# The last tap on ScalarE takes over what position 0 adds to an image's first two rows

## The chip, the cores and the metric

One core of a Trainium2 chip runs the kernel. The metric is device time in microseconds of one execution; for the kernel before it is the median of three.

## The reference

A vision tower of one block. 64 images of 3x96x96 are cut into 36 patches each and projected to 192 channels; a class token stands at position 0, so the sequence has 37 positions. Its row (position 0) is the same for every image. Then h = h + mixer(layernorm(h)), h = h + tree(layernorm(h)). The part that matters here is the start of the mixer:

```python
z = (u @ W_lin.T + b_lin).transpose(0, 2, 1)                  # 576 channels
z = jax.lax.conv_general_dilated(z, conv_w, window_strides=(1,), padding=[(K - 1, K - 1)],
        feature_group_count=z.shape[1], ...)[..., :L] + conv_b[None, :, None]   # K = 3
xs = [z[:, i * d:(i + 1) * d] for i in range(ORDER)]
v = z[:, ORDER * d:] + u.transpose(0, 2, 1)
...
for i in range(ORDER):
    v = v + jax.nn.softmax(xs[i], axis=1) * _fft_conv(h[i][None], v, Bmat[i])
```

The short convolution is causal with three taps: row l gets w2 z[l] + w1 z[l-1] + w0 z[l-2] + b. Of the patch rows of an image (positions 1 to 36), the first gets w1 z[0] and the second w0 z[0] from position 0, and z[0] is one number per channel for all images.

## The kernel before

Everything is float32. The 2304 patch rows are cut into 19 tiles of 126 rows (the last of 36), with the class token as an extra row; four tiles (14 images) make a step, so there are four full steps (0 to 3) and a last one (4) of three tiles, 8 images. The stage in question loops over steps g and over five chunks c of the 576 channels, four of 128 and one of 64; the 64 chunk carries 21 more rows, the scores of the tree, so 85 in all. I call one chunk of one step a unit and number it n = 5g + c; the last step takes its chunks in another order (the 85-row one is unit 21). Its columns are 504 a unit, 505 in step 0 (column 0 is position 0), 288 in step 4.

A unit passes three engines. TensorE projects it into a PSUM bank (`in_project`, L1001). ScalarE's `last_tap` (L592, operation at L600) writes zc = w2 z + b over all its rows. VectorE's `first_taps` (L722) adds w1 times the row before for rows 1 to 35 of each image (L733), then the share of position 0 for the first two rows of each image (L737, shown by the trace at L693, the line of the helper `tt`), and w0 times the row two before (L738). The share of position 0 is `kz`, two columns a chunk: VectorE multiplies it once a chunk in step 0 (L731). `zc_ready` then releases the bank to TensorE (two units later) and the step's rows to the transposes.

The order on every engine is written out by hand, and each engine runs its own list in order; semaphores tie them. Around the units of step g stand, on TensorE: the patch projection of a tile two steps ahead (`embed`, L967, waits for VectorE's addition of an earlier tile), the turning of normalised tokens, and the transposes of step g-1 (`turn_gates` L1015, `turn_v` L1024), where a tile's transposes wait for the exponentials of the tile before it. On VectorE: token addition and statistics, normalising (L719), maxima of the softmax (`maxima`, L743), the v tokens. On ScalarE: the exponentials (`exponentials`, L619) after each maximum, the evacuation of turned tokens (L584), and nine blocks of the convolution matrices (`blocks`, L612, 1184 or 2368 columns) between units 3 and 16. GpSimd scales the gates after the exponentials, and SyncE moves gates and tokens out and back in for the convolution over the sequence, which follows the stage: eight warming matmuls (L951), then 256 matmuls (L1092).

Of the kernel before, what the change touches and what calls it, by code (L numbers as in the profile page):

```python
# [24 lines left out]
ALU = mybir.AluOpType  # L25
ACT = mybir.ActivationFunctionType
# [4 lines left out]
PATCHES = (SIDE // PATCH) ** 2  # L31
# [40 lines left out]
def build(nc, xT, wproj, posb, wlinA, wlinB, convw, woutA, woutB, woutT, filt, fpar, lags, ident, wffi, wffo, out):  # L72
    ctx = ExitStack()
    with ctx:
        def sb(name, shape):
            return ctx.enter_context(nc.sbuf_tensor(name, shape, F32))
# [12 lines left out]
        wlinB_sb = sb("wlinB_sb", [128, ZC + NODES])  # L89
        convw_sb = sb("convw_sb", [128, len(ZCH), 6])  # L90
        kz = sb("kz", [128, len(ZCH), 2])

        woutA_sb = sb("woutA_sb", [128, D + NODES])
        woutB_sb = sb("woutB_sb", [128, D + NODES])
# [335 lines left out]
        def z_bank(n):  # L430
            return bank[4 + n % 2] if n < THREE else bank[(0, 5, 4)[(n - THREE) % 3]]
# [144 lines left out]
        def _(act):  # L576
# [15 lines left out]
            def last_tap(g, c):  # L592
                n = len(ZCH) * g + c
                ch, (cols, _) = order(g, c), columns(g)
                m = projected(ch)
                act.wait_ge(z_ready, n + 1)
                if g >= 2 and c == 0:

                    act.wait_ge(v_ready, STEPS[g - 1][0])
                nc.scalar.activation(zc[0:m, g % 2, ch, cols], z_bank(n)[0:m, cols], ACT.Identity,  # L600
                                     bias=convw_sb[0:m, ch, 3:4], scale=convw_sb[0:m, ch, 2:3]).then_inc(tap2_ready, 1)

            def blocks(n):

# [86 lines left out]
        def _(dve):  # L691
            def tt(o, a, b, op):
                return nc.vector.tensor_tensor(o, a, b, op)  # L693
# [28 lines left out]
            def first_taps(g, c):  # L722
# [6 lines left out]
                if g == 0:  # L729

                    tt(kz[0:m, ch, :], convw_sb[0:m, ch, 4:6], z_bank(n)[0:m, 0:1].broadcast_to([m, 2]),  # L731
                       ALU.mult).then_inc(kz_ready, 1)
                nc.vector.scalar_tensor_tensor(dst[:, :, 1:], src[:, :, 0:PATCHES - 1], convw_sb[0:m, ch, 1:2],  # L733
                                               dst[:, :, 1:], ALU.mult, ALU.add).then_inc(tap1_ready, 1)
                dve.wait_ge(tap1_ready, n + 1)
                dve.wait_ge(kz_ready, min(n + 1, len(ZCH)))
                tt(dst[:, :, 0:2], dst[:, :, 0:2], kz[0:m, ch, :].unsqueeze(1).broadcast_to([m, imgs, 2]), ALU.add)  # L737
                nc.vector.scalar_tensor_tensor(dst[:, :, 2:], src[:, :, 0:PATCHES - 2], convw_sb[0:m, ch, 0:1],  # L738
                                               dst[:, :, 2:], ALU.mult, ALU.add).then_inc(zc_ready, 1)

# [489 lines left out]
```

## Time and profile before

| what | us |
|---|---|
| median of 3 runs | 199.84 |
| lowest and highest | 199.43, 290.71 |
| the profiled execution | 199.29 |
| its span, first to last instruction | 197.5 |

The highest of the three lies far from the other two and plays no part in what follows. The rows further down come from the profiled execution. Its times count from the first instruction of the span; a timeline row gives the start, the duration from first start to last end, and with x2 or more it holds that many operations in a row. "Idle before" names what the engine waited for. Operations of one engine overlap a little, so what one occupies is read from start to start.

### The profile page before, as it was taken

What the parts mean: (1) busy time and instruction counts of PE and PEld (TensorE: products, weight loads), DVE (VectorE), ACT (ScalarE), POOL (GpSimd) and SP (SyncE); (2) the same over time, 40 slices, a digit from 0 to 9 for tenths busy, and PEclk for the clock granted to TensorE, in tenths of its full rate; (3) what the DMA queues carried; (4) which work ended last, traced back from release to release, by engine and by line L of the source; (5) the groups of instructions that cost most, each with busy time, mean ns of one, the idle gap of its engine ahead of it and who ended that gap; (6) DMA issues with size and microseconds to landing.
All of it is one profiled execution on the core that took longest, in us unless ns stands there. A gap on an engine that the chain in (4) does not pass through costs nothing.

```text
span 197.5 us, 2899 instructions
## 1 busy us (share of the span) xinstructions
PE 172.5 (87%) x914; PEld 135.2 (68%) x914; DVE 134.3 (68%) x416; ACT 73.9 (37%) x199; POOL 49.4 (25%) x76
## 2 busy tenths in 40 slices
PE   7599969999999999989775799999999698783874
PEld 2499938766778677544564539999997687673663
DVE  4274516874888598689998571399775498879521
ACT  2100022259756965675746310000000888620120
POOL 7502020002014342462455712000000053223000
PEclk9999999999999999999999759999999999999555
DMA  6999579887730537086488888300000000014123
GB/s 193 332 390 400 196 179 212 151 186 189 236 112 12 185 83 184 7 226 187 120 237 246 231 279 188 93 0 0 3 0 0 0 2 3 0 43 124 39 81 97
DMA packets 18565, 26.89 MB, mean 136 GB/s; under 512 B 4564, under 2 KB 13252, under 8 KB 18217
## 3 DMA queue, kind: packets, MB, share of 16 engines
q1 hardware_dynamic: 17750, 24.59, 44.1%
q0 software_dynamic: 656, 1.73, 3.2%
q10 hardware_dynamic: 144, 0.39, 0.7%
q8 instruction: 7, 0.11, 0.2%
q14 instruction: 8, 0.07, 0.1%
HBM read 19.39 MB, written 7.31 MB: 135 GB/s over the span
## 4 chain that ended last, share of the span: by engine, by line
PE 65%; DVE 15%; ACT 9%; issue 4%; DMA 3%; SPq 1%; POOL 1%; DVEq 0%; ACTq 0%; POOLq 0%
PE bank L967 16%; PE bank L1092 16%; PE bank L1001 12%; PE bank L1143 4%; PE bank L951 4%; ACT zc L661 4%; DMA xbuf<-in_xT 3%; DVE zc L733 3%; PE bank L1121 2%; DVE h L693 2%; DVE nmax L743 2%; DVE zc L738 2%; PE bank L1132 2%; PE bank L1122 2%; PE bank L1015 2%
## 5 line engine op out<-in xcount | busy, mean ns | idle before, releaser
L1092 PEld LDWEIGHTS bank<-VG,toep_sb 111*111 111x111 f32 x256 | 31.1, 178 | 1.4 <-issue 0.4
L1092 PE MATMUL bank<-VG,toep_sb 111*111 111x128 f32 (+1 forms) x256 | 32.0, 289 | 0.0
L661 ACT COPY zc<-bank 64x144 f32<-64x144 f32 (+1 forms) x54 | 14.2, 263 | 40.5 <-PE bank L1110 39.3
L550 POOL TENSOR_SCALAR stage<-stage,rsum 127x192 f32<-127x192 f32 x24 | 18.1, 768 | 35.1 <-DVE rsum L755 35.1
L1001 PE MATMUL bank<-uTA,wlinA_sb 128*128 128x504 f32 (+5 forms) x50 | 23.8, 557 | 1.2 <-ACT uTB L585 0.7
L600 ACT ACTIVATE zc<-bank,convw_sb 128x504 f32<-128x504 f32 (+5 forms) x25 | 18.1, 734 | 15.4 <-PE bank L1001 15.4
L1001 PE MATMUL bank<-uTB,wlinB_sb 128*128 128x504 f32 (+5 forms) x50 | 23.4, 549 | 0.0
L733 DVE SCALAR_TENSOR_TENSOR zc<-bank,convw_sb,zc 128x490 f32<-128x490 f32 (+3 forms) x25 | 16.9, 675 | 7.5 <-ACT zc L600 7.5
L967 PE MATMUL bank<-wproj_sb,VG 128*127 128x192 f32 x120 | 21.0, 327 | 0.5 <-DVE h L693 0.4
L967 PE MATMUL bank<-wproj_sb,xbuf 128*127 128x192 f32 x108 | 19.5, 330 | 2.0 <-DMA wproj_sb<-in_wproj 1.3
L967 PEld LDWEIGHTS bank<-wproj_sb,VG 128*127 128x127 f32 x120 | 19.6, 189 | 2.2 <-issue 2.2
L967 PEld LDWEIGHTS bank<-wproj_sb,xbuf 128*127 128x127 f32 x108 | 17.6, 190 | 4.3 <-issue 1.7
L693 DVE TENSOR_TENSOR h<-bank,h 127x192 f32<-127x192 f32 (+1 forms) x29 | 11.7, 411 | 12.9 <-PE bank L1143 7.6
L693 DVE TENSOR_TENSOR zc<-bank,VG 111x512 f32<-111x512 f32 x16 | 11.0, 687 | 11.1 <-DMA VG<-gate_rows 7.6
L619 ACT ACTIVATE stage<-bank,nmax 127x192 f32<-127x192 f32 x28 | 11.5, 418 | 13.9 <-DVE nmax L743 13.9
L738 DVE SCALAR_TENSOR_TENSOR zc<-bank,convw_sb,zc 128x476 f32<-128x476 f32 (+3 forms) x25 | 16.6, 662 | 0.0
L1001 PEld LDWEIGHTS bank<-uTB,wlinB_sb 128*128 128x128 f32 (+1 forms) x50 | 9.1, 182 | 10.2 <-issue 9.6
L569 POOL TENSOR_SCALAR vareps<-mv 127x2 f32<-127x2 f32 (+1 forms) x10 | 2.2, 224 | 51.6 <-DVE mv L709 51.6
L707 DVE BATCH_NORM_STATS2 stats<-h 127x6 f32<-127x192 f32 x38 | 13.6, 357 | 0.7
L1121 PE MATMUL bank<-woutA_sb,zc 128*127 128x213 f32 x38 | 10.5, 359 | 3.9 <-ACT zc L661 2.8
L1143 PE MATMUL bank<-wffo_sb,xbuf 128*127 128x192 f32 x38 | 11.5, 459 | 2.5 <-ACT xbuf L675 1.9
L1015 PE MATMUL bank<-ident_sb,zc 128*127 128x128 f32 x57 | 9.1, 279 | 4.4 <-ACT stage L619 2.4
(100 smaller groups left out, 264.9 us busy)
## 6 DMA issues: line engine op xcount, KB each, us to landing
VG<-in_xT SPq DMA_DIRECT2D x10, 381.0 KB, 8.7
token_rows<-stage SPq DMA_DIRECT2D x6, 567.0 KB
VG<-token_rows SPq DMA_DIRECT2D x18, 189.0 KB
xbuf<-in_xT SPq DMA_DIRECT2D x8, 381.0 KB, 16.4
toep_sb<-filter_rows SPq DMA_DIRECT2D x3, 660.8 KB
out_rows<-h SPq DMA_DIRECT2D x9, 189.0 KB
toep_sb<-filter_rows SPq DMA_DIRECT2D x3, 327.8 KB
strip_sb<-filter_rows SPq DMA_DIRECT2D x3, 327.8 KB
```

The source lines that it names most:

```text
L550: ins = nc.gpsimd.tensor_scalar(s, s, rsum[:, t, i:i + 1], None, ALU.mult)
L600: nc.scalar.activation(zc[0:m, g % 2, ch, cols], z_bank(n)[0:m, cols], ACT.Identity, bias=convw_sb[0:m, ch, 3:4], scale=convw_sb[0:m, ch, ...
L661: nc.scalar.copy(to, src[:, g, :, 1:]).then_inc(vT_copied, 1)
L693: return nc.vector.tensor_tensor(o, a, b, op)
L707: nc.vector.bn_stats(stats[:, t % 2], h[:, t]).then_inc(st_sem, 1)
L733: nc.vector.scalar_tensor_tensor(dst[:, :, 1:], src[:, :, 0:PATCHES - 1], convw_sb[0:m, ch, 1:2], dst[:, :, 1:], ALU.mult, ALU.add).then_i ...
L738: nc.vector.scalar_tensor_tensor(dst[:, :, 2:], src[:, :, 0:PATCHES - 2], convw_sb[0:m, ch, 0:1], dst[:, :, 2:], ALU.mult, ALU.add).then_i ...
L967: ins = mm(tok_bank(t)[0:ROWS, 0:D], images(t)[:, c * ROWS:(c + 1) * ROWS], wproj_sb[:, c, :], start=(c == 0), stop=(c == KCH - 1))
L1001: ins = mm(z_bank(n)[0:m, cols], w[0:rows, c0:c0 + m], src[0:rows, g % 2, cols], start=a, stop=not a)
L1092: ins = mm(y_block(n)[:, :, j:j + wide], toep[i][:, d, :], V3[:, :, d:d + wide], start=True, stop=True)
L1121: mm(dst, vTA[s % 2][:, cols], woutA_sb[:, :], start=True, stop=False)
L1143: ins = mm(f_bank(p)[0:ROWS, m * D:(m + 1) * D], coefT[:, g % 2, (2 * k + m) * ROWS:(2 * k + m + 1) * ROWS], wffo_sb[:, :], start=True, st ...
```

## The change

In step 0 nothing moves, except that VectorE also computes `kbias` = `kz` + the bias, two columns a chunk. From step 1 on VectorE leaves out its addition of `kz`. Instead ScalarE's last tap is cut in pieces: one operation for the first row of all images (14 or 8 columns, 36 apart) with the first column of `kbias` as its bias, one for the second row with the second column, and one for the rest (34 rows of each image) with the bias as before. In the chunk of 85 rows the 21 score rows get the first two positions in an operation of their own, with the plain bias. ScalarE waits once more, for all ten products and sums of step 0; the last piece signals as the one operation did.

```diff
--- before.py
+++ after.py
@@ -89,6 +89,8 @@
         wlinB_sb = sb("wlinB_sb", [128, ZC + NODES])
         convw_sb = sb("convw_sb", [128, len(ZCH), 6])
         kz = sb("kz", [128, len(ZCH), 2])
+
+        kbias = sb("kbias", [128, len(ZCH), 2])
 
         woutA_sb = sb("woutA_sb", [128, D + NODES])
         woutB_sb = sb("woutB_sb", [128, D + NODES])
@@ -597,8 +599,21 @@
                 if g >= 2 and c == 0:
 
                     act.wait_ge(v_ready, STEPS[g - 1][0])
-                nc.scalar.activation(zc[0:m, g % 2, ch, cols], z_bank(n)[0:m, cols], ACT.Identity,
-                                     bias=convw_sb[0:m, ch, 3:4], scale=convw_sb[0:m, ch, 2:3]).then_inc(tap2_ready, 1)
+                def tap(rows, dst, src, bias):
+                    return nc.scalar.activation(dst[rows], src[rows], ACT.Identity, bias=bias[rows], scale=convw_sb[rows, ch, 2:3])
+
+                if g == 0:
+                    tap(slice(0, m), zc[:, 0, ch, cols], z_bank(n)[:, cols], convw_sb[:, ch, 3:4]).then_inc(tap2_ready, 1)
+                    return
+                dst, src = (a[:, cols].rearrange("p (b l) -> p b l", l=PATCHES) for a in (zc[:, g % 2, ch], z_bank(n)))
+
+                k = ZCH[ch][1]
+                act.wait_ge(kz_ready, 2 * len(ZCH))
+                for l in range(2):
+                    tap(slice(0, k), dst[:, :, l], src[:, :, l], kbias[:, ch, l:l + 1])
+                if m > k:
+                    tap(slice(k, m), dst[:, :, 0:2], src[:, :, 0:2], convw_sb[:, ch, 3:4])
+                tap(slice(0, m), dst[:, :, 2:], src[:, :, 2:], convw_sb[:, ch, 3:4]).then_inc(tap2_ready, 1)
 
             def blocks(n):
 
@@ -730,11 +745,14 @@
 
                     tt(kz[0:m, ch, :], convw_sb[0:m, ch, 4:6], z_bank(n)[0:m, 0:1].broadcast_to([m, 2]),
                        ALU.mult).then_inc(kz_ready, 1)
+                    dve.wait_ge(kz_ready, 2 * n + 1)
+                    tt(kbias[0:m, ch, :], kz[0:m, ch, :], convw_sb[0:m, ch, 3:4].broadcast_to([m, 2]),
+                       ALU.add).then_inc(kz_ready, 1)
                 nc.vector.scalar_tensor_tensor(dst[:, :, 1:], src[:, :, 0:PATCHES - 1], convw_sb[0:m, ch, 1:2],
                                                dst[:, :, 1:], ALU.mult, ALU.add).then_inc(tap1_ready, 1)
                 dve.wait_ge(tap1_ready, n + 1)
-                dve.wait_ge(kz_ready, min(n + 1, len(ZCH)))
-                tt(dst[:, :, 0:2], dst[:, :, 0:2], kz[0:m, ch, :].unsqueeze(1).broadcast_to([m, imgs, 2]), ALU.add)
+                if g == 0:
+                    tt(dst[:, :, 0:2], dst[:, :, 0:2], kz[0:m, ch, :].unsqueeze(1).broadcast_to([m, imgs, 2]), ALU.add)
                 nc.vector.scalar_tensor_tensor(dst[:, :, 2:], src[:, :, 0:PATCHES - 2], convw_sb[0:m, ch, 0:1],
                                                dst[:, :, 2:], ALU.mult, ALU.add).then_inc(zc_ready, 1)
```

On ScalarE, from unit 5 through the exponentials to unit 7 (step 1; bank is the PSUM bank, toep_sb the convolution matrices, uTA and uTB the turned tokens), before:

```order
L612 ACTIVATE toep_sb<-toep_sb,lags_sb 111x64x37
L600 ACTIVATE zc<-bank,convw_sb 128x504
L612 ACTIVATE toep_sb<-toep_sb,lags_sb 111x64x37
L600 ACTIVATE zc<-bank,convw_sb 128x504
L612 ACTIVATE toep_sb<-toep_sb,lags_sb 111x32x37
L619 ACTIVATE stage,esum<-bank,nmax 127x3x64 x2
L600 ACTIVATE zc<-bank,convw_sb 128x504
L584 COPY uTA<-bank 128x253
L585 COPY uTB<-bank 64x253
L619 ACTIVATE stage,esum<-bank,nmax 127x3x64 x2
```

and with the change:

```order
L627 ACTIVATE toep_sb<-toep_sb,lags_sb 111x64x37
L603 ACTIVATE zc<-bank,kbias,convw_sb 128x14 x2
L603 ACTIVATE zc<-bank,convw_sb 128x14x34
L627 ACTIVATE toep_sb<-toep_sb,lags_sb 111x64x37
L603 ACTIVATE zc<-bank,kbias,convw_sb 128x14 x2
L603 ACTIVATE zc<-bank,convw_sb 128x14x34
L627 ACTIVATE toep_sb<-toep_sb,lags_sb 111x32x37
L634 ACTIVATE stage,esum<-bank,nmax 127x3x64 x2
L603 ACTIVATE zc<-bank,kbias,convw_sb 128x14 x2
L603 ACTIVATE zc<-bank,convw_sb 128x14x34
L586 COPY uTA<-bank 128x253
L587 COPY uTB<-bank 64x253
```

Each last tap of 504 columns has become two of 14 columns and one of 14x34, in the same place between its neighbours.

On VectorE, units 5 and 6 and what stands behind them (h is the token tile, nmax the maxima), before:

```order
L733 SCALAR_TENSOR_TENSOR zc<-bank,convw_sb,zc 128x14x35
L693 TENSOR_TENSOR zc<-zc,kz 128x14x2
L738 SCALAR_TENSOR_TENSOR zc<-bank,convw_sb,zc 128x14x34
L693 TENSOR_TENSOR h<-bank,pos_sb 127x192
L707 BN_STATS stats<-h 127x6
L709 BN_AGGR mv<-stats 127x2
L733 SCALAR_TENSOR_TENSOR zc<-bank,convw_sb,zc 128x14x35
L693 TENSOR_TENSOR zc<-zc,kz 128x14x2
L738 SCALAR_TENSOR_TENSOR zc<-bank,convw_sb,zc 128x14x34
L719 TENSOR_SCALAR u<-h,mv,rstd 127x192 x2
L743 TENSOR_REDUCE nmax<-bank 127x2
L749 COPY scores<-bank 127x21
```

and with the change:

```order
L751 SCALAR_TENSOR_TENSOR zc<-bank,convw_sb,zc 128x14x35
L756 SCALAR_TENSOR_TENSOR zc<-bank,convw_sb,zc 128x14x34
L708 TENSOR_TENSOR h<-bank,pos_sb 127x192
L722 BN_STATS stats<-h 127x6
L724 BN_AGGR mv<-stats 127x2
L751 SCALAR_TENSOR_TENSOR zc<-bank,convw_sb,zc 128x14x35
L756 SCALAR_TENSOR_TENSOR zc<-bank,convw_sb,zc 128x14x34
L734 TENSOR_SCALAR u<-h,mv,rstd 127x192 x2
L761 TENSOR_REDUCE nmax<-bank 127x2
L767 COPY scores<-bank 127x21
```

The 14x2 addition between the two taps is gone; nothing else has moved.

## Rows read from the trace of the kernel before

**Rows 1.** The page, busy time (share of the span) xinstructions by engine.

```profile
PE 172.5 (87%) x914; PEld 135.2 (68%) x914; DVE 134.3 (68%) x416; ACT 73.9 (37%) x199; POOL 49.4 (25%) x76
```

**Rows 2.** The page, chain that ended last, shares of the span by engine.

```profile
PE 65%; DVE 15%; ACT 9%; issue 4%; DMA 3%; SPq 1%; POOL 1%; DVEq 0%; ACTq 0%; POOLq 0%
```

**Rows 3.** Busy us by engine in three stretches, granted clock as PEclk.

```profile
core 0: us, PE busy (x) PEld busy (x) DVE busy (x) ACT busy (x) POOL busy (x), PEclk, DMA share, GB/s
50.00:80.00 30.00, 29.87 (x155) 22.71 (x154) 24.48 (x75) 19.94 (x46) 8.79 (x12) 1.00 0.44 129
...
87.00:108.30 21.30, 16.12 (x84) 11.12 (x82) 20.69 (x69) 12.51 (x44) 11.11 (x15) 1.00 0.72 199
108.30:118.80 10.50, 9.15 (x27) 5.24 (x28) 6.58 (x20) 2.88 (x14) 5.05 (x7) 0.67 0.85 256
```

**Rows 4.** Chain of waits in order of time: start us, us, what.

```profile
86.15 0.74 DVE zc L733
...
112.61 6.20 PE bank L951 x8
...
118.80 31.83 PE bank L1092 x256
```

**Rows 5.** ScalarE's timeline: start, us, operation, [idle before <-releaser].

```profile
48.04 0.76 ACT L600 ACTIVATE zc<-bank,convw_sb 128x504 f32<-128x504 f32 x1
...
54.37 0.42 ACT L619 ACTIVATE stage<-bank,nmax 127x192 f32<-127x192 f32 x1 [1.50 <-DVE nmax L743]
...
55.18 0.77 ACT L600 ACTIVATE zc<-bank,convw_sb 128x504 f32<-128x504 f32 x1
...
58.70 0.42 ACT L619 ACTIVATE stage<-bank,nmax 127x192 f32<-127x192 f32 x1 [2.23 <-DVE nmax L743]
...
64.55 0.77 ACT L600 ACTIVATE zc<-bank,convw_sb 85x504 f32<-85x504 f32 x1 [0.39 <-PE bank L1001]
...
69.88 0.77 ACT L600 ACTIVATE zc<-bank,convw_sb 128x504 f32<-128x504 f32 x1 [0.30 <-PE bank L1001]
```

**Rows 6.** VectorE's timeline, units 5, 7 and 20.

```profile
49.59 0.19 DVE L693 TENSOR_TENSOR zc<-zc,kz 128x28 f32<-128x28 f32 x1
49.70 0.71 DVE L738 SCALAR_TENSOR_TENSOR zc<-bank,convw_sb,zc 128x476 f32<-128x476 f32 x1
50.32 0.35 DVE L693 TENSOR_TENSOR h<-bank,pos_sb 127x192 f32<-127x192 f32 x1
...
55.98 0.73 DVE L733 SCALAR_TENSOR_TENSOR zc<-bank,convw_sb,zc 128x490 f32<-128x490 f32 x1 [0.42 <-ACT zc L600]
...
98.16 0.48 DVE L733 SCALAR_TENSOR_TENSOR zc<-bank,convw_sb,zc 128x280 f32<-128x280 f32 x1
```

**Rows 7.** TensorE's timeline.

```profile
50.81 2.19 PE L967 MATMUL bank<-wproj_sb,VG 128*127 128x192 f32 x12
...
54.97 0.50 PE L1015 MATMUL bank<-ident_sb,zc 128*127 128x128 f32 x3
...
59.60 0.83 PE L1015 MATMUL bank<-ident_sb,zc 128*127 128x128 f32 x6
...
86.00 1.08 PE L1001 MATMUL bank<-uTA,wlinA_sb 128*128 128x504 f32 x2 [0.51 <-DVE zc L738]
```

**Rows 8.** ScalarE by form: busy us, mean ns of one, idle before.

```profile
L600 ACT ACTIVATE zc<-bank,convw_sb 128x504 f32<-128x504 f32 x12 | 9.1, 769 | 1.7 <-PE bank L1001 1.7
...
L661 ACT COPY zc<-bank 64x144 f32<-64x144 f32 x30 | 8.3, 276 | 39.9 <-PE bank L1110 39.3
...
L600 ACT ACTIVATE zc<-bank,convw_sb 128x288 f32<-128x288 f32 x4 | 2.4, 594 | 2.7 <-PE bank L1001 2.7
```

**Rows 9.** ScalarE's timeline, operations of one kind in a row.

```profile
97.11 1.06 ACT L600 ACTIVATE zc<-bank,convw_sb 128x288 f32<-128x288 f32 x2
...
156.88 1.18 ACT L661 COPY zc<-bank 64x144 f32<-64x144 f32 x4 [0.56 <-PE bank L1110]
```

**Rows 10.** VectorE's timeline, last kernel product of step 0.

```profile
45.95 0.15 DVE L693 TENSOR_TENSOR kz<-convw_sb,bank 64x2 f32<-64x2 f32 x1 [1.75 <-ACT zc L600]
46.02 0.71 DVE L733 SCALAR_TENSOR_TENSOR zc<-bank,convw_sb,zc 64x490 f32<-64x490 f32 x1
```

## The prediction

> **What bounds the kernel now.** I read four views in this order. The page first: TensorE is busy 87% of the span, VectorE 68%, ScalarE only 37% [rows 1]; by that alone ScalarE has room. Then the chain of work that ended last: TensorE holds 65% of it, VectorE 15%, ScalarE 9% [rows 2]. Shares over a whole span hide stages, so the third view cuts the part that the change touches into stretches [rows 3]: from 50 to 80 us TensorE is busy 29.87 us of 30; from 87 to 108.3 us VectorE is busy 20.69 of 21.3 us and TensorE 16.12. After that the chain is TensorE's alone: eight 512-column matmuls from 112.61 us, then 256 convolution matmuls from 118.80 us, without a gap [rows 4]. Whatever the end of the conv stage gains or loses by 108 us is therefore passed on one to one.
>
> The fourth view is the timeline, for what is tight inside the stretches. A unit (one chunk of one step; unit n = 5g + c) goes TensorE projection, ScalarE last tap, VectorE first taps. Units 0 to 4 are step 0; 5 to 24 are changed. In steps 1 to 3 there is a ring beside TensorE: VectorE's taps, then its maximum, ScalarE's two exponentials, ScalarE's next last tap, VectorE's next taps. At 54.37 us the first exponential starts on the maximum, at 55.18 the last tap follows it with no idle time, and VectorE's taps start at 55.98 after idling 0.42 for it [rows 5, 6]. So the length of ScalarE's work is in the ring, for all its low share. The ring takes 54.37 to 58.70 us, 4.33 us, TensorE's own round takes 4.63 us (its token transposes begin at 54.97 and 59.60) [rows 5, 7]. Its slack is 0.3 us.
>
> **The change part by part.** *VectorE loses* an addition of 128x28 in 20 units. It shows as 0.19 us, but operations overlap: it starts at 49.59 and the next at 49.70, so 0.11 us is what a unit gives back [rows 6]. 20 times that is 2.1 us, four fifths of it for 504-wide units; in the 16-wide ones of the last step I take 0.09.
>
> *ScalarE gains* two operations of 14 columns a unit (three where the chunk carries the 21 score rows: units 9, 14, 19 and 21), and its main one shrinks from 504 to 476 columns. No such short one is in the trace, so I bound it. Last taps of 504 and 288 columns take 769 and 594 ns: 0.81 ns a column and 361 ns at zero columns [rows 8], so about 372 ns for 14. Two of 288 in a row take 1.06 us in all, so the second starts 0.47 us after the first, 0.12 before its end [rows 9]. Allowing 0.10 to 0.12 of overlap, a short one occupies ScalarE for 0.25 to 0.27 us. That is the central value: same function, same two per-partition operands, same banks. From above: the 64x144 copies of the later stage, which read a bank in pieces with a stride, do not overlap: four take 1.18 us at 276 ns each, so one starts every 0.30 us [rows 8, 9]. If a strided source is the reason, the new operations cost up to 0.39 each. From below, those copies have fewer operands and take 276 ns for 144 columns; at 14 columns and the slope above that is 276 - 105 = 0.17 us, the floor. So a unit adds 2 x 0.26 - 0.02 = 0.50 us on ScalarE, a score unit 0.77; the bounds for a unit are 2 x 0.17 - 0.02 = 0.32 and 2 x 0.39 + 0.12 - 0.02 = 0.9 (the main operation's own overlap lost too).
>
> The Trainium skill, "ScalarE: Activation LUTs", section "What ACT_TABLE_LOAD costs", prices an activation at 186 ns plus 0.833 ns a column, 93 ns for each pointer operand and 93 ns of overlap; for 504 columns that estimate is 792 ns, a little above the row's 769. By its figures a short one would occupy about 291 ns, an estimate, a unit 0.56 us, and the end would be 0.7 us later than in the sum below.
>
> *Step 0* gets five additions of 128x2 behind a wait for the product. The product occupies 0.07 us (the last at 45.95, the next operation at 46.02) and lasts 0.15 [rows 10]; waiting out its end and adding makes about 0.2 us a unit. VectorE idles before each of these units (1.75 us before the last) while TensorE runs on, so I cost it at nothing; if that cover were gone it would be 5 x 0.2 = 1.0 us.
>
> *The new wait* on the ten increments: the last product of step 0 is at 45.95 us, its addition would be done some 0.3 us later, and ScalarE's unit 5 starts at 48.04 [rows 5, 10]. The wait is met 1.8 us before, and costs nothing.
>
> *The sum.* I carry a delay (new minus old) from unit to unit, each at the old start time. Each unit adds 0.50 ahead of VectorE and returns 0.10 behind it; where an engine was waiting for another, the larger delay counts.
> Unit 5: ScalarE comes straight out of a table-building block, so VectorE starts 0.50 late and leaves 0.40 late. The token addition at 50.32 is behind it, and TensorE already waits for it: its tile starts at 50.81 [rows 6, 7]. TensorE is 0.40 late.
> Unit 6 follows without a gap on ScalarE: VectorE 1.0 late, 0.9 behind it. Unit 7 (through the exponentials): 1.4, then 1.3. Unit 8: 1.8, then 1.7. The gates' transposes of a step's last tile wait for exponentials that end 1.3 late, so TensorE is 1.0 late from 60 us.
> Unit 9: ScalarE was waiting 0.39 us for TensorE [rows 5], which absorbs some of it; it starts 1.2 late, is 0.77 longer, VectorE leaves 1.9 late. Unit 10 is behind two blocks with no gap: 2.5, then 2.4; the next token addition makes TensorE 2.4 late.
> Unit 11 absorbs 0.35 (ScalarE had 0.30 idle [rows 5] and VectorE was the later one by 0.1): 2.5, then 2.4. Unit 12: 2.9, then 2.8. Unit 13 absorbs 0.3: 3.0, then 2.9. From here the old chain itself runs this way: exponentials, unit 14's last tap, a block, unit 15's last tap, VectorE at 86.15 [rows 4]. Unit 14 adds 0.77, unit 15 0.50: VectorE starts unit 15 4.15 us late.
> From there VectorE is the bound, and each removed addition is a gain: nine or ten of about 0.10 give 0.95 back. Two units pay again, where ScalarE is now the last: units 18 and 20 had about 0.4 of lead (for unit 20 its two taps start at 97.11 and VectorE at 98.16 [rows 6, 9]), 0.1 and 0.15.
> End of the stage: 4.15 - 0.95 + 0.25 = 3.4 us late. The profiled execution took 199.29 us (span 197.5 and 1.8 around it), so 202.7 by its own time; it lies 0.55 below the median of 199.84. I forecast on the median: **203.2 us**.
>
> **The rivals.**
> *1. Strided operations do not overlap.* The later copies speak for it [rows 9]; against it, that the last tap itself keeps its overlap in every row. If one of the three in a unit loses its 0.12, a unit adds about 0.63 instead of 0.50; in the eleven units (5 to 15) that are in the line this is 1.4 to 1.5 more: 204.7 us, over 2% slower.
> *2. ScalarE's additions are partly absorbed.* For it: TensorE's round exceeds the ring by 0.3 us and ScalarE waits for TensorE before units 9 and 11 [rows 5]. If a short operation occupies 0.17 us, a unit adds 0.32: 11 x 0.18 = 2.0 less on the way, and the ring's slack, used once more, takes 0.3: 3.4 - 2.0 - 0.3 = 1.1, so 200.9 us.
> *3. It is as fast or faster.* One mechanism: the ring never leads, and only VectorE's stretch from 87 us counts. Its place is units 15 to 24, its price 10 x 0.10 = 1.0 us less: 198.8 us. It needs a unit to add under 0.10 + 0.30 = 0.40 us (what it returns and the ring's slack), and what comes out of the blocks to be absorbed as well. Against: ScalarE comes to units 5 and 7 without idle time [rows 5]. More than the removed 2.1 us cannot be gained, so faster by 2% (4 us) is out of reach.
> *4. The clock.* TensorE will pause about 1.3 us before the tile at 70 us and for 1.7 at 86 (it pauses 0.51 there now [rows 7]). The granted clock is 1.00 through 108.3 us, and 0.67 over 108.3 to 118.8 [rows 3], behind a stretch in which TensorE rested often. If the new pauses bring it down to 0.5 (1.2 GHz) for 4 us or so of the stage that TensorE bounds, some 2 to 4 us come on top: 206.5.
>
> **How the numbers follow.** Forecast 0.50 (own range 202.2 to 204.4), rival 1 0.22, rival 2 0.18, rival 3 0.05, rival 4 0.05. Two per cent, about what a measurement of this kernel can tell from no change, is 4.0 us: the border is 203.84. About a quarter of the forecast's own chance lies above it (0.13); with rivals 1 and 4 slower has 0.40. Faster 0.01, the rest, 0.59, within. The range leaves out rival 3 and the low part of rival 2 (below 200.4), and rival 4 and the top of rival 1 (above 205.6, where a unit adds about 0.7).
>
> **What would show it.** In the new trace: each short last tap starting 0.25 to 0.27 us after the one before (rival 1: 0.37 to 0.39); the time from one exponential to the next in a step up from 4.33 to about 4.7 us; unit 15 of VectorE near 90.3 instead of 86.15; VectorE's stretch of ten units from there about 0.7 us shorter; the 512-column matmuls starting near 116.0 instead of 112.61, with the same 6.2 us; everything behind them equally long. It is wrong if unit 15 starts under 88 us (rival 2 or 3), or if the granted clock is under 1.00 before 108 us (rival 4).

## The result and the profile after

Median 204.56 us of 4 runs (203.51 to 205.42) against 199.93 us of 4 (199.43 to 290.71, that one as before out of line). The ratio is 1.024, with a 95% interval of 1.017 to 1.031: 3.4 to 6.2 us slower; whether the loss is over 2% (4.0 us) the times don't settle. A ratio in this text compares the means of fast runs alone, those within 1.5% of the fastest of their kernel, while a median is over all runs, so where many runs of one kernel stand against few of another, the ratio can lie up to 1.3% above that of the medians. The forecast was 203.2 with a range of 200.4 to 205.6. The profiled execution took 205.12 us, its span 203.3, 5.8 more than before.

The page of the changed kernel, busy times and then the chain's shares by engine:

```profile
PE 174.4 (86%) x914; PEld 135.4 (67%) x914; DVE 133.0 (65%) x401; ACT 84.7 (42%) x243; POOL 49.4 (24%) x76
```

```profile
PE 49%; ACT 21%; DVE 17%; issue 6%; DMA 4%; SPq 1%; POOL 1%; DVEq 0%; ACTq 0%; POOLq 0%
```

ScalarE is busy 10.8 us more than in [rows 1], VectorE 1.3 less, and in the chain ScalarE has gone from 9% to 21%, TensorE from 65% to 49% [rows 2]. The stretches that answer roughly to [rows 3] (busy us by engine, PEclk the granted clock; the first holds 161 matmuls, the one in [rows 3] 155):

```profile
core 0: us, PE busy (x) PEld busy (x) DVE busy (x) ACT busy (x) POOL busy (x), PEclk, DMA share, GB/s
52.40:86.60 34.20, 32.18 (x161) 23.75 (x161) 25.34 (x71) 24.17 (x63) 8.90 (x13) 1.00 0.35 99
92.50:114.30 21.80, 16.90 (x83) 11.38 (x82) 20.48 (x60) 17.81 (x65) 11.43 (x16) 1.00 0.74 187
114.30:124.80 10.50, 9.17 (x25) 5.12 (x26) 6.53 (x22) 3.10 (x14) 4.71 (x7) 0.67 0.91 261
```

From step 1 to step 3 TensorE, which rested 0.13 us in 30 before, rests 2.0 in 34; ScalarE is busy 71% of that stretch instead of 66%. In the last third VectorE's own share is unchanged, but ScalarE's went from 12.5 of 21.3 to 17.8 of 21.8.

ScalarE's timeline, to set beside [rows 5] (start, duration to the last end, operation):

```profile
57.16 0.42 ACT L634 ACTIVATE stage<-bank,nmax 127x192 f32<-127x192 f32 x1 [1.39 <-DVE nmax L761]
...
57.97 0.63 ACT L603 ACTIVATE zc<-bank,kbias,convw_sb 128x14 f32<-128x14 f32 x2
58.47 0.76 ACT L603 ACTIVATE zc<-bank,convw_sb 128x476 f32<-128x476 f32 x1
...
61.88 0.42 ACT L634 ACTIVATE stage<-bank,nmax 127x192 f32<-127x192 f32 x1 [2.15 <-DVE nmax L761]
...
67.62 0.62 ACT L603 ACTIVATE zc<-bank,kbias,convw_sb 64x14 f32<-64x14 f32 x2
68.26 1.13 ACT L603 ACTIVATE zc<-bank,convw_sb 21x28 f32<-21x28 f32 x2
69.29 2.50 ACT L627 ACTIVATE toep_sb<-toep_sb,lags_sb 111x1184 f32<-111x1184 f32 x2
```

The ring, first exponential to first exponential, is now 61.88 - 57.16 = 4.72 us; it was 4.33. The two short pieces start at 57.97, the main one at 58.47: 0.25 us each. In the score unit the pieces start at 67.62, (67.87), 68.26 and 68.64: the third starts 0.39 behind the second, and the main one (which ends at 69.39, 0.75 after its start) 0.38 behind the third.

By form (busy us, mean ns of one), to set beside [rows 8]:

```profile
L603 ACT ACTIVATE zc<-bank,convw_sb 128x476 f32<-128x476 f32 x12 | 9.0, 751 | 0.0
...
L603 ACT ACTIVATE zc<-bank,kbias,convw_sb 128x14 f32<-128x14 f32 x24 | 7.5, 371 | 0.1
...
L603 ACT ACTIVATE zc<-bank,kbias,convw_sb 64x14 f32<-64x14 f32 x6 | 1.9, 378 | 0.0
...
L603 ACT ACTIVATE zc<-bank,convw_sb 21x28 f32<-21x28 f32 x3 | 1.1, 369 | 0.0
```

A short operation lasts 371 ns; 372 had been worked out. TensorE's timeline, beside [rows 7] and the last of [rows 4]:

```profile
27.94 1.80 PE L1019 MATMUL bank<-uTA,wlinA_sb 128*128 128x505 f32 x2 [0.72 <-ACT uTB L587]
29.54 1.89 PE L1019 MATMUL bank<-uTB,wlinB_sb 128*128 128x505 f32 x2
...
53.13 2.19 PE L985 MATMUL bank<-wproj_sb,VG 128*127 128x192 f32 x12 [0.24 <-DVE h L708]
...
62.93 0.57 PE L1033 MATMUL bank<-ident_sb,zc 128*127 128x128 f32 x3 [0.40 <-ACT stage L634]
...
74.85 2.19 PE L985 MATMUL bank<-wproj_sb,xbuf 128*127 128x192 f32 x12 [1.38 <-DVE h L708]
...
91.82 1.08 PE L1019 MATMUL bank<-uTA,wlinA_sb 128*128 128x504 f32 x2 [1.88 <-DVE zc L756]
...
118.72 6.21 PE L969 MATMUL bank<-wproj_sb 128*128 128x512 f32 x8
124.83 0.45 PE L1110 MATMUL bank<-VG,toep_sb 111*111 111x128 f32 x2
```

TensorE waits where it did not: 0.24 us at 53.13 and 1.38 at 74.85 for the token additions, 0.40 at 62.93 for the exponentials, 1.88 at 91.82 for unit 14's taps (0.51 before). The same view of the kernel before has the warming matmuls here:

```profile
112.53 6.27 PE L951 MATMUL bank<-wproj_sb 128*128 128x512 f32 x8
118.64 7.56 PE L1092 MATMUL bank<-VG,toep_sb 111*111 111x128 f32 x59
```

They start at 118.72, 6.2 us later than that, with the same 6.1 us to the convolution.

**What of the 6.2 us is the change.** The first two rows show something else: unit 0's projection, of 505 columns, takes 3.3 us from 27.94 on (31.22 is where the next matmuls start), 1.5 more than before (27.47 to 29.27). That is before any operation that the change touches, and TensorE's granted clock from 28.0 to 31.5 us is 0.53 (near 1.2 of 2.4 GHz), where it was 1.00 before:

```profile
28.00:31.50 3.50, 3.50 (x5) 1.52 (x6) 0.00 (x0) 0.03 (x1) 0.00 (x0) 0.53 0.85 182
```

So I measure inside the stage from here on: from VectorE's first tap of unit 5 to that of unit 15, and from there to unit 22 or 24. These are the rows for 5 and 15 of the kernel before, then unit 5 of the changed one (its unit 15, at 92.55, is shown with experiment 6):

```profile
48.83 0.73 DVE L733 SCALAR_TENSOR_TENSOR zc<-bank,convw_sb,zc 128x490 f32<-128x490 f32 x1 [1.25 <-ACT zc L600]
...
86.15 0.73 DVE L733 SCALAR_TENSOR_TENSOR zc<-bank,convw_sb,zc 128x490 f32<-128x490 f32 x1 [0.17 <-ACT zc L600]
```

```profile
51.24 0.73 DVE L751 SCALAR_TENSOR_TENSOR zc<-bank,convw_sb,zc 128x490 f32<-128x490 f32 x1 [1.54 <-ACT zc L603]
```

Two profiles of the kernel before and three of the changed one give these stretches:

| kernel | start of unit 5 | 5 to 15 | 15 to 22 | 15 to 24 | clock 28 to 31.5 us | span |
|---|---|---|---|---|---|---|
| before | 48.83 | 37.32 | 15.93 | 20.91 | 1.00 | 197.5 |
| before, second profile | 48.93 | 37.32 | 15.93 | 22.34 | 1.00 | 198.1 |
| changed | 51.24 | 41.31 | 15.90 | 20.72 | 0.53 | 203.3 |
| changed, second | 50.58 | 41.26 | 15.88 | 21.66 | 1.00 | 203.8 |
| changed, third | 49.31 | 41.31 | 15.91 | 20.72 | 1.00 | 200.1 |

Up to unit 22 the stretches repeat within 0.05 us, although the spans differ by 3.7. The change costs 4.0 us from unit 5 to 15, gives back 0.2 by unit 24, and makes unit 5 itself 0.5 late (third changed profile against the second of before: 49.31 - 27.66 and 48.93 - 27.80 from the projection of unit 0, 21.65 and 21.13). `drop_add` and `late_steps` below, whose unit 5 is as before, have 21.13 too; only the first profile of the kernel before has 21.36, by which it would be 0.3. Sum: 0.5 + 4.0 - 0.2 = 4.3 us, which is 2.1% and inside the interval. The first profile of the changed kernel has 1.9 us more before unit 5 from the clock and the loads at the start, and 0.4 us less behind the stage: 4.3 + 1.9 - 0.4 = 5.8, its whole difference.

### The profile page after: what moved, and what is told of

It reads as the page before. It is cut to its first block, busy times and chain, and to the rows that moved or that the text cites. A ratio compares the mean times of both kernels' runs of the same rounds, so it can differ in the third digit from the quotient of the medians.

```text
span 203.3 us, 2920 instructions
## 1 busy us (share of the span) xinstructions
PE 174.4 (86%) x914; PEld 135.4 (67%) x914; DVE 133.0 (65%) x401; ACT 84.7 (42%) x243; POOL 49.4 (24%) x76
## 4 chain that ended last, share of the span: by engine, by line
PE 49%; ACT 21%; DVE 17%; issue 6%; DMA 4%; SPq 1%; POOL 1%; DVEq 0%; ACTq 0%; POOLq 0%
PE bank L1110 16%; PE bank L985 9%; ACT zc L603 7%; PE bank L1019 7%; ACT stage L634 4%; DVE zc L751 4%; ACT zc L676 4%; PE bank L969 4%; PE bank L1161 4%; DMA xbuf<-in_xT 4%; DVE nmax L761 3%; ACT toep_sb L627 2%; DVE zc L756 2%; DVE h L708 2%; PE bank L1139 2%
## 5 line engine op out<-in xcount | busy, mean ns | idle before, releaser
L1019 PE MATMUL bank<-uTA,wlinA_sb 128*128 128x504 f32 (+5 forms) x50 | 24.6, 573 | 2.6 <-DVE zc L756 1.9
L603 ACT ACTIVATE zc<-bank,convw_sb 128x476 f32<-128x476 f32 (+7 forms) x29 | 19.5, 672 | 13.0 <-PE bank L1019 12.8
L1019 PE MATMUL bank<-uTB,wlinB_sb 128*128 128x504 f32 (+5 forms) x50 | 24.3, 567 | 0.0
L603 ACT ACTIVATE zc<-bank,kbias,convw_sb 128x14 f32<-128x14 f32 (+3 forms) x40 | 12.4, 370 | 1.1 <-PE bank L1019 1.0
```

Source lines behind the costliest of these rows:

```text
L603: return nc.scalar.activation(dst[rows], src[rows], ACT.Identity, bias=bias[rows], scale=convw_sb[rows, ch, 2:3])
L1019: ins = mm(z_bank(n)[0:m, cols], w[0:rows, c0:c0 + m], src[0:rows, g % 2, cols], start=a, stop=not a)
```

## The experiments

Experiments 2 and 8 start from the kernel before, 3 to 7, 9 and 10 from the changed one; `...` in a diff marks what is left out.

**1. The same two kernels again.** The changed kernel a second and a third time, and the one before a second time.

> The changed kernel once more. In its first profile the stage ended 6.2 us late, and 2.2 us of that stood there before any changed operation: TensorE started step 0 0.47 us late and its granted clock was 0.53 from 28.0 to 31.5 us. Theory A (the clock there is chance, the change costs about 4): some executions have 1.00 there, such a one spans about 201.5 us, and the median ratio is between 1.018 and 1.025. Rival B (the low clock belongs to the changed program): every profile of it shows 0.5 near 28 to 31 us and a span of 203 to 204, while the kernel before never does.

> The changed kernel, profiled a third time. Unit 5 to 15 41.3 us and 15 to 22 15.9. Theory A: the clock from 28 to 31.5 us is 1.00 or about 0.5, by chance, and the stretch up to unit 5 is 1.5 to 2 us shorter in the first case; rival B: it is about 0.5 again.

> The kernel before, profiled once more, as the control for the stretches used so far. If they measure the kernel and not the execution: unit 5 to 15 on VectorE 37.32 us and 15 to 22 15.93, each within 0.03, whatever the span is. The granted clock between 24 and 36 us and behind 104 us may differ from the first profile if its fall there is chance (theory A); rival B says that it is 1.00 from 28 to 31.5 us in every execution of this kernel.

The second, timed against 17 runs of the kernel before: 203.81 us (203.27 to 205.65, 6 runs), before 200.05 (196.27 to 202.79); ratio 1.031, interval 1.023 to 1.038. The third took 201.9 in its one run, the kernel before 199.94 and 199.9. The stretches are in the table.

Theory A missed in part: it expected a span near 201.5 us where the clock is 1.00 at 28 us, and a ratio of at most 1.025. The second profile has the 1.00 and spans 203.8. Against the third it begins unit 0 1.3 us later, takes 0.9 more from unit 15 to 24 (its clock is 0.82 from 108 to 112 us and 0.50 from 112 to 118, the third's 1.00 and 0.72), and 1.5 more behind the start of the convolution. The interval of 1.023 to 1.038 also leaves out the 2.1% of the stretches, but two other counts side with them. The medians of all executions are 204.01 us (11) and 199.88 (49, without the one out of line), 4.1 apart. Executions with the same mean granted clock of 0.954 took 203.27 and 203.29 us with the change and 198.19 to 199.81 before (seven, median 198.6), 4.7 apart.

Clock rows of the kernel before in its second profile (stretch, length, then busy us; the clock is the third number from the end):

```profile
28.00:31.50 3.50, 3.50 (x16) 2.57 (x16) 0.86 (x3) 0.77 (x1) 0.00 (x0) 1.00 0.82 189
...
104.00:108.00 4.00, 3.69 (x12) 3.02 (x12) 2.47 (x10) 1.36 (x5) 2.37 (x4) 0.57 0.88 250
```

It keeps 1.00 at 28 us but has 0.57 from 104 to 108 us, where its first profile had 1.00 until past 108; that is the 1.4 us by which its stretch 15 to 24 is longer. Of fourteen profiles of this study three have a clock of 0.53 to 0.57 from 28.0 to 31.5 us (the first of the changed kernel, `kbias_only` and `picked_merged` below) and the rest 1.00. Rival B in its strong form is out, since the changed program also runs without the fall. All three are among the ten profiles with the extra sums in step 0, and none among the four without. But the fall lies ahead of the first operation that differs, and four are too few to say that those never have it there.

**2. The gain alone.** VectorE's addition is left out from step 1 on and ScalarE's tap stays whole, so this kernel leaves out position 0's share there.

```diff
-                dve.wait_ge(kz_ready, min(n + 1, len(ZCH)))
-                tt(dst[:, :, 0:2], dst[:, :, 0:2], kz[0:m, ch, :]...)
+                if g == 0:
+                    dve.wait_ge(kz_ready, n + 1)
+                    tt(dst[:, :, 0:2], dst[:, :, 0:2], kz[0:m, ch, :]...)
```

> Leaves out what position 0 adds to an image's first two rows from step 1 on: VectorE's addition is gone and ScalarE's last tap is whole, as before. It measures the gain alone. Theory A (VectorE leads only from unit 15 on): 0.7 to 1.3 us less than before, about 199.0, and the second taps of unit 15 to the end of the stage nearly all of it. Rival C (the additions are also in the ring of the middle steps): up to 2.1 us less, 197.8.

197.54 us against 200.05 (12 and 17 runs), ratio 0.994, interval 0.989 to 1.000. Unit 5 to 15 37.07 us (0.25 less), 15 to 24 20.05 (0.86 less): 1.1 us in all, four fifths of it behind unit 15, as theory A has it; 0.31 of that is the addition of unit 15 alone, which occupied VectorE from 86.92 to 87.23 us in the kernel before instead of the usual 0.1. VectorE waits for ScalarE before units 5 to 10 and 12 to 15, and most of what an addition gives there goes into that wait. With everything else in place, leaving out the additions wins 1.1 us, about half of 20 x 0.1; a form of this change that cost ScalarE nothing would win that.

**3. The cost alone.** ScalarE's tap in its pieces with the plain bias, VectorE's addition kept.

```diff
-                    tap(slice(0, k), dst[:, :, l], src[:, :, l], kbias[:, ch, l:l + 1])
+                    tap(slice(0, k), dst[:, :, l], src[:, :, l], convw_sb[:, ch, 3:4])
...
-                if g == 0:
-                    tt(dst[:, :, 0:2], ...)
+                tt(dst[:, :, 0:2], ...)
```

> ScalarE's last tap is cut as in the change, with the plain bias in every piece, and VectorE keeps its addition: the cost alone. Theory A (each short operation of 0.25 us lies in one line from unit 5 to 15): 5 to 6 us more than before, 205 to 206, being the change's 4 and the 1 to 2 us that the additions give back. Rival D (the change's loss comes from something else, the extra wait or step 0): no more than the change itself, 204.

206.43 us (204.67 to 208.51, 4 runs) against 200.05, ratio 1.040, interval 1.028 to 1.051. Unit 5 to 15 41.85 us, 4.5 more than before; 15 to 24 21.37, 0.5 more. With unit 5's own 0.5 that is 5.5 us: theory A. Rival D falls, since this kernel has the extra wait and sums as the change has and is 1.2 us slower. Cost 5.5, and the changed kernel's 4.3: the additions give back 1.2.

**4. One short operation instead of two or three.** It has 28 columns and the plain bias, and VectorE's addition is kept.

```diff
-                for l in range(2):
-                    tap(slice(0, k), dst[:, :, l], ...)
-                if m > k:
-                    tap(slice(k, m), dst[:, :, 0:2], ...)
+                tap(slice(0, m), dst[:, :, 0:2], src[:, :, 0:2], convw_sb[:, ch, 3:4])
...
-                if g == 0:
-                    tt(dst[:, :, 0:2], ...)
+                tt(dst[:, :, 0:2], ...)
```

> The last tap of units 5 to 24 is cut into one operation of 28 columns (first two rows, plain bias) and one of 476; VectorE keeps its addition. One short operation instead of two (three in score units). Read from VectorE's start of unit 5 to its start of unit 15, which is 37.32 us before, 41.31 with the change, 41.85 with all pieces and the addition kept. Theory A (every short operation costs its occupancy in one line, about 0.25 us): unit 5's own delay 0.25, and 37.32 + 10 x 0.26 less what the waits for TensorE absorb (0.6) = 39.3. Rival F (a threshold: the ring's slack of 0.3 us hides one short operation altogether): 38.0 or less, since only the units behind blocks still count.

202.06 us in its one run. Unit 5 to 15 is 38.91 us: 1.6 more than before, where ten operations of 0.25 are 2.5. The second piece (and the third in units 9 and 14) costs 41.85 - 38.91 = 2.9. So neither expectation is exact. The table counts from unit 5 how much later than in the kernel before VectorE starts each unit (us); the last line is the walk of the forecast.

| kernel | 6 | 8 | 9 | 10 | 11 | 12 | 13 | 14 | 15 |
|---|---|---|---|---|---|---|---|---|---|
| one short operation | 0.24 | 0.73 | 0.63 | 0.86 | 0.86 | 1.11 | 1.12 | 1.36 | 1.59 |
| all pieces, addition kept | 0.47 | 1.44 | 1.92 | 2.40 | 2.39 | 2.89 | 3.07 | 4.05 | 4.53 |
| changed | 0.48 | 1.26 | 1.66 | 2.13 | 2.10 | 2.53 | 2.61 | 3.51 | 3.99 |
| forecast | 0.5 | 1.3 | 1.5 | 2.0 | 2.0 | 2.4 | 2.5 | 3.2 | 3.65 |

With one short operation the delay grows by 0.25 a unit and does not grow at units 9, 11 and 13: a third is absorbed. With all pieces unit 11 still absorbs its whole 0.5, and unit 13 0.3. So the second short operation is partly absorbed too: of the 2.9 us the third ones make 1.05 (experiment 9), and the ten second ones 1.9 instead of 2.5. The absorbing units are those before which ScalarE had waited for TensorE (0.39, 0.30 and 0.19 us in the kernel before).

ScalarE's ring in this kernel (x2 in the middle row is the short operation and the main one):

```profile
54.57 0.42 ACT L631 ACTIVATE stage<-bank,nmax 127x192 f32<-127x192 f32 x1 [1.49 <-DVE nmax L757]
...
55.38 1.02 ACT L603 ACTIVATE zc<-bank,convw_sb 128x28 f32<-128x28 f32 x2
...
59.14 0.42 ACT L631 ACTIVATE stage<-bank,nmax 127x192 f32<-127x192 f32 x1 [2.24 <-DVE nmax L757]
```

59.14 - 54.57 = 4.57 us, 0.24 more than before and just under TensorE's round of 4.63. With two pieces the ring is 4.72 even after VectorE's 0.1 is returned, and longer than that round. TensorE's waits fit this: here it has none before 0.53 us at 71.23, in the changed kernel 0.24 at 53.13 and 0.40 at 62.93. That the slack of 0.3 us in [rows 5, 7] is used up by one operation is read from these, not tested apart.

**5. Early units only.** The change in units 5 to 14 (`folded(n)` is `5 <= n < 15`; other units keep the whole tap and the addition).

> The change only in steps 1 and 2, units 5 to 14. Theory A: from unit 5 to unit 15 as with the change less unit 15's own 0.5, so 40.8 us on VectorE (37.32 before); from unit 15 to 24 as before, 20.9; about 4.0 us over before in all, 204. Rival E (late units carry part of the loss): clearly less than 4.

202.16 us (200.80 to 204.74, 4 runs) against 199.82, ratio 1.013, interval 1.006 to 1.019. Unit 5 to 15 40.82 us, 15 to 22 15.83 (15.93 before). The stretch is as expected to 0.02; the time is 1.8 us under the expectation, in a measurement whose runs lie 4 us apart.

**6. Late units only.** The change in units 15 to 24.

> The change only in steps 3 and 4, units 15 to 24; units 5 to 14 as before. Theory A: unit 15 starts on VectorE 0.5 us late, then the nine removed additions give 0.95 back and units 18 and 20 take 0.25, so 0.1 to 0.4 us less than before or equal, 199.6. Rival E (the late units cost as much as the early ones): 1 us or more slower, 201.

200.51 us (198.49 to 202.27, 6 runs) against 200.05; ratio 1.015, interval 1.007 to 1.023. The medians differ by 0.2% only, so the times don't settle it; the trace puts the change itself at 0.3 us. Unit 5 to 15 is 37.81 us (the 0.5 of unit 15), 15 to 22 15.90, 15 to 24 20.71 (20.91 before): 0.3 us slower at unit 24. Theory A had 0.1 to 0.4 gained. The rows in which VectorE waits for ScalarE:

```profile
87.45 0.73 DVE L754 SCALAR_TENSOR_TENSOR zc<-bank,convw_sb,zc 128x490 f32<-128x490 f32 x1 [0.65 <-ACT zc L606]
...
99.58 0.51 DVE L754 SCALAR_TENSOR_TENSOR zc<-bank,convw_sb,zc 128x280 f32<-128x280 f32 x1 [0.67 <-ACT zc L606]
```

Unit 20 waits 0.67 us where 0.15 had been put down, and takes back what the removed additions gave. The changed kernel has the same row, and ScalarE's timeline shows why:

```profile
92.55 0.73 DVE L751 SCALAR_TENSOR_TENSOR zc<-bank,convw_sb,zc 128x490 f32<-128x490 f32 x1 [0.74 <-ACT zc L603]
...
104.68 0.51 DVE L751 SCALAR_TENSOR_TENSOR zc<-bank,convw_sb,zc 128x280 f32<-128x280 f32 x1 [0.67 <-ACT zc L603]
```

```profile
96.73 0.37 ACT L586 COPY uTA<-bank 128x253 f32<-128x253 f32 x1 [1.69 <-PE bank L1002]
...
98.06 0.62 ACT L603 ACTIVATE zc<-bank,kbias,convw_sb 128x14 f32<-128x14 f32 x2
...
99.49 0.44 ACT L634 ACTIVATE stage<-bank,nmax 127x192 f32<-127x192 f32 x1
...
100.30 0.65 ACT L603 ACTIVATE zc<-bank,kbias,convw_sb 64x14 f32<-64x14 f32 x2
...
101.99 0.40 ACT L634 ACTIVATE stage<-bank,nmax 127x192 f32<-127x192 f32 x1
...
103.57 0.61 ACT L603 ACTIVATE zc<-bank,kbias,convw_sb 128x8 f32<-128x8 f32 x2
104.06 0.59 ACT L603 ACTIVATE zc<-bank,convw_sb 128x272 f32<-128x272 f32 x1
104.52 0.62 ACT L603 ACTIVATE zc<-bank,kbias,convw_sb 64x8 f32<-64x8 f32 x2
```

The exponentials that answer to those at 101.99, in the kernel before:

```profile
95.51 0.42 ACT L619 ACTIVATE stage<-bank,nmax 127x192 f32<-127x192 f32 x1 [0.44 <-DVE nmax L743]
```

From 96.73 to 104.65 us ScalarE has no idle time: the late exponentials at 99.49 follow unit 18's pieces, unit 19 (a score unit) takes 1.7 us, and the exponentials at 101.99 start behind it; in the kernel before they started after 0.44 us of idle, on the maximum. ScalarE had become the bound of this stretch, not the one of a single unit.

**7. Step 0's part only.** The five sums of `kz` and the bias, used by nobody.

> Only step 0's extra: five sums of kz and bias on VectorE, used by nobody; taps and additions as before. Theory A (hidden while TensorE runs on): from unit 5 on everything equal to before (unit 5 to 15 37.3 us, 5 to 24 58.2), and from unit 0's first taps to unit 5's 18.3 us, 0.2 less than before's 18.48 because only unit 0's own start moves. Rival G (TensorE waits for them): 0.2 to 1.0 us longer before unit 5.

Unit 5 to 15 37.32 us, 15 to 22 15.94: nothing behind step 0. From unit 0's first tap to unit 5's 18.14 us, less than the 18.25 to 18.48 of the kernel before, since only unit 0's start moves. From unit 15 to 24 it takes 22.10, where 20.9 was expected, with the granted clock down to 0.86 from 104 to 108 us and 0.72 from 108 to 112. Its one run took 202.11 us, and its clock from 28.0 to 31.5 us is low as well:

```profile
28.00:31.50 3.50, 3.34 (x4) 1.36 (x5) 0.00 (x0) 0.10 (x1) 0.00 (x0) 0.55 0.63 137
```

A control without that is `late_steps`, which has the sums and a clock of 1.00 there: from the projection of unit 0 to unit 5 it takes 21.13 us, as the kernel before in its second profile.

**8. The addition on GpSimd.** If ScalarE and VectorE are in the ring, the work could leave both. In steps 1 to 3 GpSimd adds the shares of a whole step in two operations, behind the step's last tap; TensorE's transposes wait for them. Step 4 stays as before.

```diff
+            def add_first(g):
+                cols, imgs = columns(g)
+                pool.wait_ge(zc_ready, len(ZCH) * (g + 1))
+                for a, b, m in ((0, len(ZCH) - 1, 128), (len(ZCH) - 1, len(ZCH), ZCH[-1][1])):
+                    dst = zc[0:m, g % 2, a:b, 1:cols.stop].rearrange("p c (b l) -> p c b l", l=PATCHES)[:, :, :, 0:2]
+                    nc.gpsimd.tensor_tensor(dst, dst, kz[0:m, a:b, :]..., ALU.add).then_inc(first_ready, 1)
```

> The kernel before, but in steps 1 to 3 GpSimd adds kz for a whole step at once (two operations, behind the step's last second tap and before its transposes), instead of VectorE in each unit; step 4 as before. ScalarE's last tap stays whole. Theory A (the ring may be shortened, never lengthened): unit 5 to 15 as with the addition dropped, 37.07 us; unit 15 to 20 11.5 instead of 12.0; 0.5 to 0.9 us less than before, 199.2. Rival H (the transposes wait for GpSimd behind its scaling, or the two engines get in each other's way): TensorE waits for GpSimd at the turn of a step, 0 to 2 us more than before.

204.39 us (203.80 to 206.04, 6 runs) against 199.82, ratio 1.028, interval 1.022 to 1.034. It is rival H, and beyond its 0 to 2 us: unit 5 to 15 takes 40.02 us, 2.7 more than before, and 15 to 24 22.60, 1.7 more. Unit 5 to 7 is 7.04 us, as with the addition dropped, but 11 to 12 takes 6.6 us instead of 4.3. GpSimd's timeline at the turn from step 1, and TensorE's transposes that wait for it:

```profile
67.71 1.51 POOL L551 TENSOR_SCALAR stage<-stage,rsum 127x192 f32<-127x192 f32 x2 [3.65 <-DVE rsum L769]
69.19 0.23 POOL L532 TENSOR_SCALAR vareps<-mv 127x4 f32<-127x4 f32 x1
69.50 1.04 POOL L535 TENSOR_TENSOR rstd<-vareps,neghalf 127x4 f32<-127x4 f32 x1
70.53 1.52 POOL L551 TENSOR_SCALAR stage<-stage,rsum 127x192 f32<-127x192 f32 x2
72.01 0.58 POOL L559 TENSOR_TENSOR zc<-zc,kz 128x112 f32<-128x112 f32 x2
```

```profile
72.69 0.57 PE L1031 MATMUL bank<-ident_sb,zc 128*127 128x128 f32 x3 [2.19 <-issue]
```

The addition itself is cheap (two operations, 0.58 us), but stands behind the scaling of the last tiles and a reciprocal root, and is done at 72.59; the transposes start at 72.69 after 2.2 us of idle. The profile names no releaser there ("issue"); that it is GpSimd follows from the program's wait and the 0.1 us between the two.

**9. The score unit's third operation.** Two short operations over all 85 partitions, and none for the score rows by themselves; `kz` and `kbias` are computed for these rows too (0 and the bias).

```diff
-                    tap(slice(0, k), dst[:, :, l], src[:, :, l], kbias[:, ch, l:l + 1])
-                if m > k:
-                    tap(slice(k, m), dst[:, :, 0:2], src[:, :, 0:2], convw_sb[:, ch, 3:4])
+                    tap(slice(0, m), dst[:, :, l], src[:, :, l], kbias[:, ch, l:l + 1])
```

> The change, but in the chunk of 85 rows the two short operations cover all 85 partitions (kz and kbias are computed for the 21 score rows too, where they are 0 and the bias), so the third short operation goes. In the changed kernel's trace a score unit's pieces start 0.25, 0.39 and 0.38 us after one another instead of 0.25: where the partitions change from one operation to the next, the overlap is gone. Theory A (a score unit costs 1.0 for that reason and 0.5 without it): unit 5 to 15 on VectorE 40.2 to 40.5 us instead of 41.3, unit 15 to 24 0.4 us less than the 20.72 of the change, because unit 20 waits only 0.2. In all 1.3 us less than the changed kernel, 202.7. Rival I (the third operation costs its 0.25 like the others): 0.5 us less up to unit 15, nothing behind it.

203.10 us (202.42 to 204.28, 4 runs) against 199.74, ratio 1.027, interval 1.019 to 1.035. Unit 5 to 15 40.26 us instead of 41.31, 15 to 22 15.39 instead of 15.90: 1.6 us less than the changed kernel up to unit 22, more than the expected 1.3. From 15 to 24 it takes 21.30, not the 0.4 less than 20.72 that was expected, with a granted clock of 0.57 from 108 to 112 us, where the changed kernel had 1.00; so the last two units can't be compared. The pieces of unit 9:

```profile
66.17 0.62 ACT L603 ACTIVATE zc<-bank,kbias,convw_sb 85x14 f32<-85x14 f32 x2
66.68 0.74 ACT L603 ACTIVATE zc<-bank,convw_sb 85x476 f32<-85x476 f32 x1
67.32 2.51 ACT L624 ACTIVATE toep_sb<-toep_sb,lags_sb 111x1184 f32<-111x1184 f32 x2
```

66.17, 66.68, 67.32: 0.51 us for both short ones and the main one at once behind them. The third operation did not cost its 0.25, it cost 0.5: its own 0.39 and the overlap of the main one. From unit 19 to unit 20 the delay against the kernel before grows by 0.1 us only, in the changed kernel by 0.64.

**10. Only where ScalarE is not the last.** The merged form in units 16, 17, 19 and 21 to 24.

> The same merged form, but only in units 16, 17, 19 and 21 to 24, where ScalarE is not the last to be ready; all others as before, with VectorE's addition. Theory A: unit 5 to 15 as before, 37.32; unit 15 to 24 six times 0.1 less than before's 20.91, 20.3; the stage ends 0.7 us earlier than before, 199.2, less than a measurement of the time resolves. Rival E (ScalarE is the last somewhere here too): 20.6 or more.

198.78 us (196.92 to 202.36, 12 runs) against 199.74 (196.70 to 201.90, 16 runs); ratio 1.001, interval 0.995 to 1.006: no difference that the times can tell. Unit 5 to 15 37.32 us, 15 to 22 15.53, 0.4 less than before with four of the seven additions in it, the 0.1 each that was worked out. From 15 to 24 it takes 21.31, in the range of rival E, but its granted clock is 0.55 or less from 106 us on (before: 1.00 to 108), so the last units decide nothing. It is the best form of the idea that I found, and it is worth less than the times resolve.

## Why the prediction was right, and where not

**The bound and the mechanism** held. The ring was named with its 0.3 us of slack and grew from 4.33 to 4.72 us (4.7 had been forecast); TensorE waits for the token additions at the two places that were named, 1.38 us at the second (1.3); it is 0.4 late at the first, after unit 5. In the third changed profile, with no low clock ahead of the stage, unit 15 starts at 90.62 us (90.3 forecast) and the 512-column matmuls at 117.10 (116.0). One sign of being wrong did show as it was written: the granted clock was under 1.00 before 108 us, 0.53 from 28.0 to 31.5, in the first profile. That fall lies ahead of the change and is not what rival 4 describes.

**The price of a short operation** held: 0.25 us from start to start (0.25 to 0.27), 371 ns long. Rival 1, that strided sources cost the overlap, is out for 128-partition operations. The estimate of 0.291 us from the Trainium skill, "ScalarE: Activation LUTs", section "What ACT_TABLE_LOAD costs", is above the 0.25 of the rows: by its figures one lasts 384 ns, an estimate, and overlaps by 93; here it is 371 ns and 0.12 us.

**The score units** are the first term that was mis-sized. They were put down as 0.77 us each and cost 1.0: 0.25 + 0.39 + 0.38 - 0.02, because here the third operation, on 21 partitions from 64 on, did not overlap with the one before it nor with the one behind it. Its width is not the reason: in `one_short` 28 columns from partition 0 on kept the overlap (the two rows at 55.38 last 1.02 us together, 379 and 748 ns by form). Nor is it any change of partitions: at 104.52 an operation on 64 partitions starts 0.13 us before the one on 128 ends. That the start at partition 64 is the reason was not tested apart. The merged form shows the size: 1.05 us less from unit 5 to 15 for two such units. The walk had unit 5 to 15 3.65 us longer; it was 3.99.

**The gain behind unit 15** is the second: 0.95 back, less 0.25 for units 18 and 20, was forecast, 0.7 in all; measured 0.2. The additions did give about what was put down (0.86 when dropped alone, with luck: 0.31 of it was one addition), but unit 20 waits 0.67 instead of 0.15. The step that failed is "two units pay again": it set ScalarE's lead before each unit against the delay of that unit alone, and did not see that exponentials and taps of units 18 to 20 would close up into one piece of work without idle time. Experiment 9 says what filled it: without the third operation of unit 19, unit 20 comes 0.5 us earlier, and what is left of its loss, 0.2, is near the 0.15 put down. So the delay of unit 19 had to be carried on to unit 20.

**Step 0 and the new wait** cost nothing, as said [rows 10]: `late_steps` shows it for step 0, and with one short operation unit 5 comes 0.24 us late, which is that operation and leaves nothing for the wait. **Rival 2** (absorption) has a part that is true, and that the walk had counted: units 9, 11 and 13 absorb a third of the first 0.25 and a quarter of the second. Its price of 0.17 for a short operation is out. **Rival 3** was out by a wide margin: VectorE's gain without any cost is 1.1 us, and ScalarE's cost 5.5. **Rival 4** is settled only in part: the clock does move executions of the same kernel, before and changed, by 1.4 us late in the stage and 1.9 at its start (with the loads), but no profile shows it falling where the new pauses lie, from 50 to 95 us. Whether the fall at 28 us comes more often with a longer step 0 stays open.

In sum the change costs 4.3 us where 3.4 were forecast, and the border of 2% lies between the two.

## What to carry to other kernels

A share of 37% busy does not make an engine free: ask whether its next operation starts without idle time, and whether someone waits for its end. Moving 0.1 us of pipelined work from one engine to another as operations of its own costs at least their fixed part, here 0.25 us each. The exchange can pay only in places where the receiving engine has that lead, over the whole chain of its neighbouring work and not for the one operation. When runs scatter by two per cent, count from one operation to another inside the stage: those stretches repeated within 0.05 us here, as long as no low clock fell into them.

## What the runs showed of the hardware

- On ScalarE an operation overlapped with the one before it by 0.12 us when both had the same partitions (two of 14 columns and 371 ns start 0.25 us apart), by 0.13 from 128 partitions to the first 64 (104.65 against 104.52), and not at all from 64 partitions to 21 that start at partition 64, and from those to 85: 0.39 and 0.38 us from start to start for 378 and 369 ns.
- The same program had a granted clock of 1.00 or 0.53 to 0.57 in the same stretch in different executions: from 28.0 to 31.5 us in the changed kernel (1.00 and 0.53), from 104 to 108 us in the kernel before (1.00 and 0.57), which made a stretch of its work 1.4 us longer.
